# A four-layer program with routed experts: expert tiles by half sequence instead of by sequence, shorter step distances, and ring sizes changed

**Profile.** The page is one execution under the profiler, slowest core; times in us unless marked ns, Lnnn a source line. Parts: engine busy times, 40 slices in busy tenths (PEclk is TensorE's granted clock), DMA queues, the critical chain, the costliest instruction groups (busy, mean ns, idle before and its releaser), DMA issues.

```text
span 1210.7 us, 14691 instructions
## 1 busy us (share of the span) xinstructions
PE 863.0 (71%) x4024; PEld 570.7 (47%) x4024; DVE 834.3 (69%) x1871; ACT 648.6 (54%) x1041; POOL 708.1 (58%) x618
## 2 busy tenths in 40 slices
PE   4286785864688998787789977578687878634354
PEld 2032331321346765444556654256586878423254
DVE  3487969976866867878887889996555555566611
ACT  1467364472288888549578863353653454423331
POOL 3587868759865656887747577774127411442123
PEclk9699888885988998899889987688887898756577
DMA  8645435336534666645346556333765455100021
GB/s 275 115 114 129 117 82 130 104 89 166 120 114 113 200 184 191 200 115 157 104 136 182 155 167 181 76 104 99 235 187 152 136 153 158 42 22 12 19 63 31
DMA packets 135378, 155.28 MB, mean 128 GB/s; under 512 B 16069, under 2 KB 85822, under 8 KB 135168
## 3 DMA queue, kind: packets, MB, share of 16 engines
q1 hardware_dynamic: 128208, 138.83, 42.0%
q0 software_dynamic: 7088, 15.51, 4.0%
HBM read 134.35 MB, written 23.25 MB: 130 GB/s over the span
## 4 chain that ended last, share of the span: by engine, by line
PE 34%; DVE 23%; issue 14%; POOL 12%; ACT 9%; SPq 4%; DMA 2%; DVEq 0%; POOLq 0%; ACTq 0%
PE ps L923 8%; PE ps L901 6%; POOL ring L554 5%; PE ps L987 5%; ACT L663 4%; DVE ps L1148 4%; PE ps L941 3%; DVE ring L1148 3%; POOL ring L562 3%; ACT ps L692 2%; PE ps L924 2%; POOL token_scratch L576 2%; PE ps L885 1%; SPq L395 1%; PE ps L1084 1%
## 5 line engine op out<-in xcount | busy, mean ns | idle before, releaser
L554 POOL TENSOR_TENSOR ring<-chan,ring 128x512 f32<-128x512 f32 x256 | 322.3, 1276 | 183.3 <-DVE ps L1148 84.8
L901 PE MATMUL ps<-ring,consts_s 128*128 128x512 f32 x512 | 291.9, 699 | 85.8 <-POOL ring L562 85.5
L663 ACT ACT_TABLE_LOAD x181 | 232.2, 1283 | 68.1 <-PE ps L924 23.3
L923 PE MATMUL ps<-xgT,w_s 128*112 128x128 f32 x1104 | 209.8, 317 | 66.5 <-DVE act_s L1270 48.3
L692 ACT ACTIVATE ps<-chan,neg_a 128x512 f32<-128x512 f32 x256 | 175.8, 690 | 137.5 <-DVE ring L1156 74.4
L923 PEld LDWEIGHTS ps<-xgT,w_s 128*112 128x112 f32 x1104 | 173.3, 197 | 90.9 <-DVE act_s L1270 52.2
L901 PEld LDWEIGHTS ps<-ring,consts_s 128*128 128x128 f32 x512 | 105.7, 223 | 212.1 <-POOL ring L562 113.7
L562 POOL TENSOR_TENSOR ring<-ring 128x512 f32<-128x512 f32 x128 | 164.3, 1284 | 2.8 <-DVE ring L1148 2.5
L1270 DVE TENSOR_TENSOR act_s<-ps,sg 112x384 f32<-112x384 f32 x92 | 50.9, 553 | 122.4 <-PE ps L989 86.4
L924 PE MATMUL ps<-sel,bias_s 72*112 72x128 bf16 x552 | 129.7, 235 | 0.0
L1148 DVE TENSOR_TENSOR_SCAN ring<-ps,carry,ring 128x512 f32<-128x512 f32 x64 | 81.8, 1278 | 47.4 <-ACT ps L692 31.7
(11 more groups left out here) (246 smaller groups left out, 1242.4 us busy)
## 6 DMA issues: line engine op xcount, KB each, us to landing
ring<-bc_scratch SPq DMA_DIRECT2D x128, 512.0 KB, 5.7
w_s<-in_w SPq DMA_DIRECT2D x92, 336.0 KB, 4.0
w_s<-in_w SPq DMA_DIRECT2D x92, 168.0 KB, 5.0
xg<-token_scratch SPq DMA_DIRECT2D x20, 256.0 KB, 5.8
expert_scratch<-yo SPq DMA_DIRECT2D x20, 256.0 KB, 5.7
dispatch_scratch<-ring POOLq DMA_DIRECT2D x1, 2064.0 KB
chan<-dispatch_scratch SPq DMA_DIRECT2D x8, 258.0 KB, 2.9
res<-in_x SPq DMA_DIRECT2D x8, 256.0 KB, 13.0
```

The lines of the kernel that those rows point to most:

```text
L554: G.tensor_tensor(bx[:, g % UR, :], dtu[:, b % 2, h, :], bc[:, m % BCR, 0, :], ALU.mult)\
L663: S.preload_act_table_set(which)
L901: mm(yacc[:, h, :], ident, hc[:, (b * N + n) % CR, h, :], start=False, stop=(n == N - 1)).then_inc(acc_done, 1)
L923: mm(o_, w1_s[:, j % W1R, at:at + IC], tokens, start=True, stop=False)
```

**Old kernel.**

- time, median of 3 runs: 1208.23 us (1206.52 to 1210.28)
- the profiled execution: time, span: 1212.52 us, 1210.7 us
- PE busy: 863.0 us, 71% of the span
- DVE busy: 834.3 us, 69%
- POOL busy: 708.1 us, 58%
- ACT busy: 648.6 us, 54%
- chain that ended last: PE 34%, DVE 23%, issue 14%, POOL 12%, ACT 9%
- granted TensorE clock, mean: 0.83

**Task.**

```python
x = x + mamba(layernorm(x))       # d_inner 256, 16 states: h = exp(dt*A)*h + dt*B*u ; y = sum_n C*h
x = x + moe_top2(layernorm(x))    # 8 experts, hidden 336: (a * silu(g)) @ W2, the two best, softmax weights
x = x + linear_attn(layernorm(x)) # phi = elu+1, decaying sums of k*v and k, division, gate, output product
x = x + moe_top1(layernorm(x))    # 8 experts of capacity 256, hidden 512, gelu; dispatch over all 4096 tokens
```

**Change tried.** The second layer's experts go by part (`UNITS`, eight units of up to 15 tiles) where they went by sequence (four of up to 23). The steps of tiles, gathers, attention and last routing are now worked out from one another in absolute step numbers, and the links of routing, attention and last routing stand one or two steps apart where two to four stood between them. The order of the small products and of the calls within a step is new: those of attention and last routing come first. The ring for the first half's states (`HR`) has 3 places for 2, the one for gated products (`AR`) 6 for 5. `xd` shares memory with `xn_a`, and `x2n` with the attention's `num`.

```diff
-    NTL = (2 * T + E * (TR - 1)) // TR
     GRP = 4
-    NG = -(-NTL // GRP)
     MAXT = -(-T // TR)
-    W1R, W2R, AR, BCR, UR = 4, 2 * GRP, GRP + 1, 6, 4
-    HR, CR = 2, 3
-    assert PARTS == 2 and W1R == GRP and UR + HR + CR * NH == 3 * UR
-
-    SCAN0 = 15
-    D_F, D_E, D_C, D_G = 18, 29, 93, 115
-    TILE0 = 14
-    TILE_AT = [TILE0 + p for p in range(NTL)]
-    LOAD_AT = [TILE_AT[p - W1R] + 1 - (2 * N if p < W1R else 0) for p in range(NTL)]
-    TOKENS_AT = [TILE_AT[GRP * g] for g in range(NG)]
-    OUTS_AT = [TILE_AT[min(GRP * g + GRP, NTL) - 1] + 2 for g in range(NG)]
-    GATHER_AT = [OUTS_AT[NG - 1] + 4, OUTS_AT[NG - 1] + 10]
-    SOONER = 5
-    LAST = 14
+    W1R, W2R, AR, BCR, UR = 4, 2 * GRP, 6, 6, 4
+    HR, CR = 3, 3
+    BC0 = UR + HR + CR * NH
+    assert PARTS == 2 and W1R == GRP
+
+    UNITS = [(b,) for b in range(NB)]
+    NU = len(UNITS)
+    UNIT_OF = {b: u for u, unit in enumerate(UNITS) for b in unit}
+    NTL = [(2 * H * len(unit) + E * (TR - 1)) // TR for unit in UNITS]
+    TILES = [range(sum(NTL[:u]), sum(NTL[:u + 1])) for u in range(NU)]
+    GROUPS = [[TILES[u][m:m + GRP] for m in range(0, NTL[u], GRP)] for u in range(NU)]
+    NG = [len(groups) for groups in GROUPS]
+    GROUP = [tiles for groups in GROUPS for tiles in groups]
+    UNIT_GROUPS = [range(sum(NG[:u]), sum(NG[:u + 1])) for u in range(NU)]
+    GROUP_OF = {j: g for g, tiles in enumerate(GROUP) for j in tiles}
+    MOST = max(NTL)
+
+    SCAN0, D_F = 15, 18
 
     def scan_at(b):
         return SCAN0 + N * b
 
-    STEPS = scan_at(NB - 1) + D_G + LAST + 1
+    ROUTED, TILE_STEP, OUTS_STEP, GATHER_STEP, COMBINE_STEP = [], [], [], {}, {}
+    for unit, ntl in zip(UNITS, NTL):
+        ROUTED.append(scan_at(unit[-1]) + D_F + 5)
+        first_tile = ROUTED[-1] + NT * len(unit) + 5
+        if TILE_STEP:
+            first_tile = max(first_tile, TILE_STEP[-1] + 1)
+        OUTS_STEP += [first_tile + min(m + GRP, ntl) - 1 + 2 for m in range(0, ntl, GRP)]
+        TILE_STEP += [first_tile + m for m in range(ntl)]
+        for m, b in enumerate(unit):
+            GATHER_STEP[b] = OUTS_STEP[-1] + 4 + 6 * m
+            COMBINE_STEP[b] = GATHER_STEP[b] + 5
+    TOKENS_STEP = [TILE_STEP[tiles[0]] for tiles in GROUP]
+    LOAD_STEP = []
+    for u in range(NU):
+        for m, j in enumerate(TILES[u]):
+            at = TILE_STEP[j - W1R] + 1 if j >= W1R else 0
+            LOAD_STEP.append(max(at, ROUTED[u] + 1 + m) if m < W1R else at)
+    ATT = []
+    for b in range(NB):
+        ATT.append(max([COMBINE_STEP[b]] + [at + 8 for at in ATT[-1:]]))
+    MOE = [next(m for m in range(at + 10, at + 30) if not any(a + 2 <= m + 3 < a + 4 for a in ATT)) for at in ATT]
+    assert all(m1 - m0 >= 7 for m0, m1 in zip(MOE, MOE[1:]))
+
+    STEPS = MOE[-1] + 8
...
+        xd = xn_a[0:XR, :, :].rearrange("p t d -> p (t d)")
...
+        x2n = num.rearrange("p (t d) -> p t d", d=D)
...
         def side_fills(t):
 
-            first, last = [], []
+            now, first, out_of, last = [], [], [], []
+            for b, k in attention_at(t):
+                now += [(n, b) for n in {2: ("attn.T",), 3: ("k", "q"), 4: ("v",), 5: ("den",), 7: ("wide",),
+                                         8: ("gate",), 10: ("attn",)}.get(k, ())]
+            for b, k in moe_at(t):
+                now += [(n, b) for n in {3: ("moe.T",), 4: ("logits",), 5: ("rank",)}.get(k, ())]
+            for b, k in parts_at(t, D_F):
+                now += [(n, b) for n in {2: ("ffn.T",)}.get(k, ())]
+                out_of += [(n, b) for n in {0: ("out",), 2: ("route",), 3: ("pair",)}.get(k, ())]
             for b, k in parts_at(t, -SCAN0):
                 first += [(n, b) for n in {3: ("in.T",), 8: ("in.xd",), 10: ("in.dt0", "in.dt1")}.get(k, ())]
                 last += [(n, b) for n in {5: ("in.x0",), 6: ("in.x1",), 7: ("in.z0",), 8: ("in.z1",)}.get(k, ())]
-            for b, k in parts_at(t, D_F):
-                first += [(n, b) for n in {1: ("out",), 5: ("ffn.T",), 7: ("route",), 9: ("pair",)}.get(k, ())]
-            for i, k in batches_at(t, D_E):
-                first += [(f"xg{g}", i) for g in range(NG) if k == TOKENS_AT[g] - 2]
-                first += [(f"o{g}", i) for g in range(NG) if k == OUTS_AT[g]]
-            for b, k in parts_at(t, D_C):
-                first += [(n, b) for n in {3: ("attn.T",), 5: ("k", "q"), 7: ("v",), 9: ("den",), 12: ("wide",),
-                                           17: ("attn",)}.get(k, ())]
-                last += [(n, b) for n in {14: ("gate",)}.get(k, ())]
-            for b, k in parts_at(t, D_G):
-                first += [(n, b) for n in {5: ("moe.T",), 7: ("logits",), 9: ("rank",)}.get(k, ())]
-            return first + last
+            first += [("xg", g) for g in range(len(GROUP)) if t == TOKENS_STEP[g] - 2]
+            first += [("o", g) for g in range(len(GROUP)) if t == OUTS_STEP[g]]
+            return now + first + out_of + last
...
+            def experts(t):
+                for u in range(NU):
+                    for g in UNIT_GROUPS[u]:
+                        if t == TOKENS_STEP[g] - 4:
+                            load_tokens(u, g)
+                for j, at in enumerate(LOAD_STEP):
+                    if t == at:
+                        load_weights(j)
+                for u in range(NU):
+                    for g in UNIT_GROUPS[u]:
+                        if t == OUTS_STEP[g] + 2:
+                            store_outputs(u, g)
...
+            def scatter(u, k):
+                if not 0 <= k < len(UNITS[u]) * NT:
+                    return
+                b, tt = UNITS[u][k // NT], k % NT
+                if k == 0:
+                    pool.wait_ge(slot_ready, u + 1)
+                    pool.wait_ge(xn_ready["ffn"], UNITS[u][-1] + 1)
+                    if u < 2:
+                        pool.wait_ge(xs_zeroed, 2 * 16)
+                    else:
+                        wait_last_two(pool, xg_loaded, u - 2)
+                for c in range(2):
+                    G.indirect_dma_start(
+                        out=xs_dram[u % 2],
+                        out_offset=bass.IndirectOffsetOnAxis(ap=slot[:, u, b % PARTS, c, tt:tt + 1], axis=0),
+                        in_=xn_f[:, b % PARTS, tt, :], in_offset=None, bounds_check=MOST * TR - 1, oob_is_err=False)\
+                        .then_inc(xs_scattered[u], 16)
+
+            def gather(b, tt):
+                if not 0 <= tt < NT:
+                    return
+                u = UNIT_OF[b]
+                if tt == 0:
+                    wait_last_two(pool, yo_stored, u)
+                    if b:
+                        pool.wait_ge(combined, 2 * b)
+                for c in range(2):
+                    G.indirect_dma_start(
+                        out=got[:, c, tt, :], out_offset=None, in_=ys_dram[u % 2],
+                        in_offset=bass.IndirectOffsetOnAxis(ap=slot[:, u, b % PARTS, c, tt:tt + 1], axis=0),
+                        bounds_check=MOST * TR - 1, oob_is_err=False).then_inc(gathered, 16)
...
             def attention(b, k):
-                if k == 8:
+                if k == 4:
                     pool.wait_ge(q_ready, b + 1)
                     pool.wait_ge(sk_ready, b + 1)
                     G.tensor_tensor(qk, q, sk, ALU.mult).then_inc(qk_ready, 1)
-                if k == 9:
+                if k == 5:
                     after_read(pool, "v", b)
                     pool.wait_ge(kx_ready, b + 1)
                     G.tensor_tensor(kv, kx, v, ALU.mult).then_inc(kv_ready, 1)
-                if k == 11:
+                if k == 6:
                     pool.wait_ge(skv_ready, b + 1)
                     G.tensor_tensor(num, q, skv, ALU.mult).then_inc(num_ready, 1)
...
+                for u, k in units_at(t):
+                    scatter(u, k)
+                for b in range(NB):
+                    gather(b, t - GATHER_STEP[b])
+                for b, k in attention_at(t):
...
@@ -833,25 +862,23 @@
                         decays(b, k, 0)
                 for b, k in parts_at(t, -SCAN0):
                     inputs(b, k)
-                for b, k in parts_at(t, D_F):
-                    route(b, k)
-                for i, k in batches_at(t, D_E):
-                    experts(i, k)
+                experts(t)
                 for b, k in parts_at(t, 1):
                     if 0 <= k < N:
                         keep_state(b, k)
                 for b, k in parts_at(t, 0):
                     if 0 <= k < N:
                         decays(b, k, 1)
-                for b, k in parts_at(t, D_C):
-                    attention(b, k)
-                for b, k in parts_at(t, D_G):
-                    moe(b, k)
                 for b, k in parts_at(t, -SCAN0):
                     inputs_silu(b, k)
-                for i, k in batches_at(t, D_E):
-                    experts_silu(i, k)
-                for b, k in parts_at(t, D_C):
+                for b, k in attention_at(t):
```

(141 more changed lines are left out.)

224 lines of the change are left out of this document (83 added, 141 removed).

**Outcome.** New time over old: 1.0703, so slower.

The changed kernel takes 1288.68 us (median of 4 runs, 1288.15 to 1300.88) against 1207.38 us. The ratio of the mean times is 1.0703, with an interval of 1.0629 to 1.0777. By the medians it is slower by 81 us where 22 us less were forecast. The profiled execution is the longest of the four: 1300.88 us, its span 1299.1 us. So what is read from its profile lies up to 12 us above the median.

The account below looks back on a forecast made before the run. The prediction took the first layer's scan steps as the spine, with PE and DVE both carrying it beside tiles. It summed 1208 plus 77 (scan) minus 97 (tail) minus 3 (states) to about 1185 us, range 1135 to 1240.

Parts of the forecast that it names:

- 77 and 97: The forecast's two main terms: 77 us more for the first layer's scan, 97 us less for what follows it.
- PE and DVE both carry the scan: First layer's scan beside expert tiles: between 650 and 700 us PE is busy 43.75 us and DVE 37.28.
- the 96 steps behind the first 32: First layer's scan from 200 us to 828 us: 6.5 us a step before, 7.35 expected after the change.
- steps with a tile alone: Scan steps beside an expert tile without attention: 16 scans in 50 us, 6.25 us a step.
- crowded ones: Scan steps beside a tile and attention: 13 scans in 50 us, 7.7 us a step.
- The two rates: Scan step times read from the earlier profile: 6.25 us with a tile alone, 7.7 with a tile and attention.
- the 77: First layer's scan: 705 us instead of 628 for its last 96 steps, so plus 77 us.
- the tail: After the scan's end: 382 us before, about 285 expected, 97 less.
- The covered routing of the last part: After the scan: the seventh part's tiles cover the eighth's routing, so the dip to 7 tiles at 900 to 950 us goes.
- a third place for the states: In the scan: one more buffer place frees a little of its waits, counted as 3 us less.
- choke at 8.0 us a step: Scan where tile, attention, routing and dispatch meet: it gives back 140 us, kernel about 1250 us; chance of slower 0.31.

**Why the prediction was wrong.**

**The main cause.** Three terms make up the 81 us. Experts by part, with the rings and shared memory of the change but as many tiles as before and the old order of calls, would be 45 us faster than the kernel before (1162 us; that run leaves out pairs of later tiles to hold the number of tiles). The 28 tiles that the finer units add for experts whose last tile is not full take 63 us. The new order of calls and the new distances take another 63 us: with the old ones put back and nothing else changed the kernel took 1225.5 us, against 1288.7. (Taken in the other order, the order costs 49 us with 92 tiles and the 28 tiles then 77.) The prediction had the first two in its sum, and nothing for the third, as large a loss as the tiles. The third is not the whole miss: with the old order and distances back the kernel was still 18 us slower than the kernel before, where 22 us less were forecast. Its scan ended 88 us later and its tail, with the old and longer distances, was 74 us shorter, where 77 and 97 were forecast.

**How the order costs it.** In the new arrangement ACT reads the products of attention, routing and last routing in the step in which PE makes them. PE makes them after the step's tile and accumulation, so ACT stands still for them: 156 us over its six lines of such waits, against 46 with the old order back. Everything queued behind stands too, and the tile's Silu is one of those: from 200 us to the scan's end DVE waited 63.1 us for it and PE 46.5, and with the old order back 9.4 and 10.3. In that stretch DVE had 611 us of work and stood 194 us in the changed kernel; with the old order back it had 605 and stood 113. PE and ACT had 58 and 45 us less to do there, with six tiles fewer beside the scan; 33 of ACT's 45 are table loads. With the Silu alone put ahead of those reads 25 us came back, and DVE's wait for the next exponential rose from 75.0 to 108.1 us at the scan of the first half, so moving the Silu alone does not remove the stop. Doubling the distances while each read stayed in its product's step gave 4 us, within the intervals.

What part of the 63 us the same-step read has was not shown. The order of making, the order of reading and the step of reading have to fit one another on two banks, and the step of reading was not tried apart from the rest; DVE reads some of attention's and last routing's products in the step of their making too. A rival stands untested beside it: the new order makes ACT change its function table more often, 239 times against 213 with the old order back, 33 us of ACT's time, and 225 times with the Silu first. That the loads are not all of it is shown by the new order with the experts by sequence: 185 loads against 181 before, and 110 us more time.

The Trainium skill, in "Trainium Architecture — The Big Picture", section "Inside one NeuronCore", says that every engine runs its own instruction stream and that only semaphores tie them. The trace agrees: in one step ACT waited 3.25 us for PE, and PE, its own work done, then waited 3.25 us for the Silu that ACT had behind that wait and behind a table load of 1.28 us.

**Step by step.** The prediction said that PE and DVE both carry the scan where tiles run beside it: not so in the changed kernel. With 128 instructions added to DVE (87.4 us by their lengths, 54.6 us more busy time) the scan ended where it had ended; with the tiles' bias products gone PE had 74 us less to do and 20 us came back. The busiest engine was not the limit; what is left is the round trip through PE, ACT and DVE (ACT's own work, 57% of the span, was not changed by itself). The Trainium skill, in "Perfetto Trace Analysis", section "Identifying the Most-Contended Engine", advises to work first on the engine with the highest occupancy, and to judge TensorE by its rate of useful work and its weight loads and not by busy matmuls. By that count DVE leads here (66% of the span, against 52% for the weight loads), and the run with added DVE work says otherwise. The next section of that page of the Trainium skill, "Optimization Strategy", advises to look for the semaphore that ends the engine's gaps, and the waits told here are that reading.

It said that the 96 steps behind the first 32 will take 7.35 us each, between the rates of steps with a tile alone and of crowded ones: this is the step of the sum that failed. They took 8.3 us (207.1 to 1004.3 us), so the scan ended 176 us later, 169 of them in these steps, where 77 were counted. The two rates came from steps in the old order, with one pass beside the tile. With the old order put back the scan ended at 917 us, 88 later than before and with 84 tiles beside it for 90: near the 77, so the estimate of the work was fair for the old order, and the new order is what it left out.

It said that the tail, from the scan's end to the end of the kernel, gets 97 us shorter: 87 in the changed kernel, so this nearly held. The covered routing of the last part was as forecast: the tiles ran at 9 to 10 in 50 us with no dip.

It gave 3 us to a third place for the states: not shown, and too small to matter. The rings and the shared memory are in the run of 1225.5 us as well, so they are no part of the 63 us.

It said that the time ends slower if tile, attention, routing and dispatch choke at 8.0 us a step, about 1250 us: that is the side on which it ended, with the right place named. At the measured 8.3 us the same sum gives about 1280 us, near the 1288.7. It stood as the condition of a loss with a chance of 0.31, and not as a term, though the changed tables of the small products stood in the diff: the prediction counted them only as fewer steps between links, and not as a change of who waits for whom within a step.

**What to carry to other kernels.**

When engines run one list of steps in order, look in a changed schedule for each read that now falls into the step of its write: what stands behind it in the reader's queue stops too, and the waits show on other engines' lines. Count the table loads of the new order as well (here 239 for 213). A rate taken from crowded steps holds only for the order in which those steps ran. Finer units that round up bring tiles of their own; count them by the price in the stage where they land (here 63 to 77 us for 28), and set them against what the earlier start saves.

**What was not expected of the hardware.**

128 added DVE instructions of 683 ns, 87.4 us together, raised DVE's busy time by 54.6 us and moved the end of the scan by 0.2 us; of the kernel's 17 us more, two runs do not show that they are more than noise. PE, at 75% the busiest engine, gave back 20 us for 74 us less of busy time.

A change of ACT's table took 1283 ns on the mean of the changed kernel's 239 loads, and in the timeline the Silu starts 0.02 us after the load ends, at 704.61 against 704.59 us. The Trainium skill, in "ScalarE: Activation LUTs", section "What ACT_TABLE_LOAD costs", gives the same 1283 ns and about 1380 ns of draining beside it; the load agrees, and the draining does not show at this load, which starts 0.01 us after the end of the activation before it (703.31 against 703.30); the 239 loads together have 68.6 us of idle time before them, 0.29 us each.
